# Attention turns in 64-row halves at the end of a step, and a feed-forward transpose by VectorE and DMA

**Trace summary.** The page is one execution under the profiler, slowest core; times in us unless marked ns, Lnnn a source line. Parts: engine busy times, 40 slices in busy tenths (PEclk is TensorE's granted clock), DMA queues, the critical chain, the costliest instruction groups (busy, mean ns, idle before and its releaser), DMA issues. The chain is left out here.

```text
span 2288.6 us, 40244 instructions
## 1 busy us (share of the span) xinstructions
PE 2263.8 (99%) x15394; PEld 1402.5 (61%) x15394; DVE 1739.0 (76%) x3768; ACT 1629.3 (71%) x3087; POOL 200.9 (9%) x237
## 2 busy tenths in 40 slices
PE   8999999999999999999999999999999999999998
PEld 4555555555555556555555555554588888888887
DVE  8898998888999897888989898996435444554543
ACT  4677888899999898989988899999723323332332
POOL 3211100011000102000010211001100000000000
PEclk9999999999999999999999999999999999999999
DMA  3110001100000200000020000205500000000000
GB/s 101 32 26 16 5 20 40 38 20 20 20 20 1 58 20 20 19 20 19 1 56 19 20 20 19 77 1 189 161 2 10 1 10 10 10 1 10 10 1 19
DMA packets 40035, 66.48 MB, mean 29 GB/s; under 512 B 9376, under 2 KB 19488, under 8 KB 38432
## 3 DMA queue, kind: packets, MB, share of 16 engines
q1 hardware_dynamic: 35136, 52.35, 8.2%
q0 software_dynamic: 4704, 11.53, 1.7%
HBM read 28.20 MB, written 4.19 MB: 14 GB/s over the span
## 5 line engine op out<-in xcount | busy, mean ns | idle before, releaser
L720 ACT ACTIVATE PR<-bank 128x512 f32<-128x512 f32 (+1 forms) x2176 | 1094.0, 593 | 71.2 <-PE bank L1067 67.8
L810 DVE TENSOR_REDUCE pm<-bank 128x1 f32<-128x512 f32 x1422 | 921.0, 685 | 130.9 <-PE bank L1041 112.0
L1084 PE MATMUL bank<-PR,V 128*17 128x512 f32 (+3 forms) x4608 | 553.3, 562 | 0.3 <-POOL PR L618 0.3
L1466 PE MATMUL bank<-e_hid,e_h_sb 128*128 128x512 f32 x2048 | 466.2, 390 | 0.0
L1062 PE MATMUL bank<-MR,ones 64*128 64x512 f32 (+3 forms) x2304 | 458.8, 385 | 0.9 <-DVE pm L810 0.3
L1466 PEld LDWEIGHTS bank<-e_hid,e_h_sb 128*128 128x128 f32 x2048 | 384.0, 188 | 80.9 <-DVE e_hid L1329 1.5
L1281 ACT ACTIVATE e_tmp<-bank,scales 128x512 f32<-128x512 f32 x128 | 88.3, 690 | 330.2 <-PE bank L1466 330.0
L1062 PEld LDWEIGHTS bank<-MR,ones 64*128 64x128 f32 x2304 | 235.0, 185 | 77.4 <-ACT PR L720 41.3
L813 DVE CUSTOM_DVE_ANT_0 bank<-bank,below 128x256 f32<-128x256 f32 (+3 forms) x512 | 240.2, 514 | 34.5 <-PE bank L1041 33.0
L705 ACT ACTIVATE mx_sb<-bank 128x512 f32<-128x512 f32 x370 | 221.3, 598 | 60.4 <-PE bank L1041 54.5
L805 DVE TENSOR_REDUCE pm<-mx_sb 128x1 f32<-128x512 f32 x370 | 250.3, 677 | 1.0 <-ACT mx_sb L705 0.8
(11 more groups left out here) (139 smaller groups left out, 1736.4 us busy)
## 6 DMA issues: line engine op xcount, KB each, us to landing
xnT<-in_h_dram SPq DMA_DIRECT2D x8, 1024.0 KB, 4.9
KA<-qk_hi SPq DMA_DIRECT2D x88, 64.0 KB, 2.2
KA<-qk_lo SPq DMA_DIRECT2D x88, 64.0 KB, 2.2
QX<-qk_hi SPq DMA_DIRECT2D x80, 64.0 KB, 2.2
QX<-qk_lo SPq DMA_DIRECT2D x80, 64.0 KB, 2.2
xres<-in_x_dram SPq DMA_DIRECT2D x8, 512.0 KB, 8.1
e_h_sb<-in_h_dram POOLq DMA_DIRECT2D x2, 2048.0 KB, 11.1
e_h_sb<-in_h_dram POOLq DMA_DIRECT2D x1, 4096.0 KB, 23.6
```

The source lines that it names most:

```text
L720: act.activation(PR[:, s % NPB, h, off:QB], ring_bank("score", s, h)[:, off:QB], ACT.Exp).then_inc(exp_done, 1)
L810: dve.reduce_max(pm[:, B % 2, i, a, p, 1 + c:2 + c], bank[:, :], AX.X).then_inc(mx_done, 1)
L1084: last = pe.matmul(ACC[32 * h:32 * h + VW, q:QB], V[:, v_tile(B, tile), GH * (B // NJ % 2) + h, :], PR[:, s % NPB, h, at:at + QB - q], sta ...
L1466: last = pe.matmul(RING[(4 + n) % NR][:, :], w[:, c, P * o:P * (o + 1)], hid[:, (T + layer) % 2, part, c, :], start=(c == 0 and part == 0) ...
```

**Old kernel.**

- time, median of 3: 2289.11 us (2288.85 to 2290.13)
- the profiled execution: 2290.18 us
- its span, first to last instruction: 2288.6 us
- TensorE, matmuls busy: 2263.8 us, 99%
- TensorE, weight loads busy: 1402.5 us, 61%
- VectorE busy: 1739.0 us, 76%
- ScalarE busy: 1629.3 us, 71%
- GpSimd busy: 200.9 us, 9%
- TensorE's granted clock, mean share of full speed: 0.997
- DMA packets: 40035 (under 512 B: 9376)

**Task.**

```python
x = L0_attn_x                                        # (1, 4096, 256)
x = _layernorm(x + attention(x, gamma, beta, w_qkv))  # causal softmax(q k^T / 4) v on a layernormed x
h = silu((x @ w1.T) * s1) * ((x @ w2.T) * s2)         # 256 -> 1024
h = gelu((h @ h1.T) * s_h1)                           # 1024 -> 1024
h = gelu((h @ h2.T) * s_h2)                           # 1024 -> 1024
x = _layernorm(x + (h @ w3.T) * s3)                   # 1024 -> 256
```

**Patch.** Attention: `maxT` and `acc` become one operation, `turn`, at the place in the step where they stood one after the other. It takes two banks. Each of the old 128x128 turns becomes two 64x64 ones, one in each row half of the array and into its own bank; the left half of a bank takes the maxima, the right half the accumulator. The accumulator comes first. The maxima are turned by a matmul with an identity of type fp32r in place of a float32 transpose. ScalarE copies each half out by itself, so four copies of half the size stand for two. The bank model has new lengths, so banks are handed round in another order.

Feed-forward: the turn by TensorE, and VectorE's second normalised copy for it, go away. VectorE turns the normalised tokens within blocks of 32x32, and 32 DMAs for each block of tokens, issued by SyncE, put these blocks in their places. The normalisation moves from hidden unit 9 to hidden unit 5, and the split of the turned tokens in two parts from after hidden unit 15 to after hidden unit 14.

```diff
-LENGTHS = {"qk": (1900, 1100), "v": (1900, 500), "maxT": (600, 500), "acc": (600, 400), "direct": (1750, 1200)}
+LENGTHS = {"qk": (1900, 1100), "v": (1900, 500), "turn": (460, (690, 170)), "direct": (1750, 1200)}
+BLOCK = 32
+NORM_AT, SPLIT_AT = 5, 14
...
-            turns.setdefault(START[B] - MAX_AHEAD + 1, []).append(("maxT", B))
+            turns.setdefault(START[B] - MAX_AHEAD + 1, []).append(("turn", B))
...
-                turns.setdefault(START[B] - MAX_AHEAD + 1, []).append(("acc", B - 2))
...
-        after.setdefault(START[NB - 1] + 1, []).append(("acc", NB - 2))
+        after.setdefault(START[NB - 1] + 1, []).append(("turn", NB))
...
-            def copy_max(B):
-                act.wait_ge(mt_ready, B + 1)
+            def copy_max(B, a):
+                act.wait_ge(mt_ready, 2 * B + a + 1)
                 if B >= NM:
                     act.wait_ge(st_ready, st_count(START[B - NM + 1] - 1, GH - 1))
-                act.activation(MR[:, B % NM, :], ring_bank("maxT", B)[:, :], ACT.Copy).then_inc(mrow_done, 1)
+                row = MR[:, B % NM, :].rearrange("k (i a q) -> k a i q", i=TI, a=2)
+                act.activation(row[:, a, :, :], ring_bank("turn", B, a)[:, 0:QB // 2].rearrange("k (i q) -> k i q", i=TI),
+                               ACT.Copy).then_inc(mrow_done, 1)
...
-                turned = ring_bank("acc", B)[:, :].rearrange("p (i h w) -> p i h w", i=TI, h=GH)
-                act.activation(sums[:, :, :, :], turned[:, :, :, 0:VW], ACT.Copy).then_inc(sums_done, 1)
+                turned = ring_bank("turn", B + 2, a)[:, QB // 2:QB].rearrange("p (i h w) -> p i h w", i=TI, h=GH // 2)
+                act.activation(sums[:, :, GH // 2 * a:GH // 2 * (a + 1), :], turned[:, :, :, 0:VW], ACT.Copy)\
+                   .then_inc(sums_done, 1)
...
-            def transpose_max(B):
-                ring_free("maxT", B)
-                pe.wait_ge(mneg_done, B + 1)
-                for i in range(TI):
-                    last = pe.transpose(ring_bank("maxT", B)[:, P * i:P * (i + 1)], mneg[:, i, :].bitcast(fp32),
-                                        ident[:, :])
-                last.then_inc(mt_ready, 1)
+            def turn(B):
+                for a in range(2):
+                    ring_free("turn", B, a)
+                if B >= 2:
+                    pe.wait_ge(acc_done, B - 1)
+                    for i in range(TI):
+                        for a in range(2):
+                            last = pe.transpose(ring_bank("turn", B, a)[:, QB // 2 + HALF * i:QB // 2 + HALF * (i + 1)],
+                                                acc_sb[rows(a), P * i:P * (i + 1)], ident[rows(a), rows(a)])
+                            if i == TI - 1:
+                                last.then_inc(at_ready, 1)
+                if B < NB:
+                    pe.wait_ge(mneg_done, B + 1)
+                    for i in range(TI):
+                        for a in range(2):
+                            last = pe.matmul(ring_bank("turn", B, a)[:, HALF * i:HALF * (i + 1)], mneg[rows(a), i, :],
+                                             ident_r[rows(a), rows(a)], start=True, stop=True)
+                            if i == TI - 1:
+                                last.then_inc(mt_ready, 1)
...
-            def transpose_acc(B):
-                ring_free("acc", B)
-                pe.wait_ge(acc_done, B + 1)
-                for i in range(TI):
-                    last = pe.transpose(ring_bank("acc", B)[:, P * i:P * (i + 1)], acc_sb[:, P * i:P * (i + 1)],
-                                        ident[:, :])
-                last.then_inc(at_ready, 1)
...
+                def move(T):
+                    sp.wait_ge(x1_turned, T)
+                    if T >= 2:
+                        sp.wait_ge(x1t_lo, EC * (T - 1))
+                    source = turned[:, :].rearrange("a (i f r q) -> a r i f q", i=TI, f=EC, r=NT)
+                    target = x1_rows[:, :, :].rearrange("a f (i c q) -> a c i f q", i=TI, c=NT)
+                    for c in range(NT):
+                        for r in range(NT):
+                            for f in range(EC):
+                                sp.dma_start(target[BLOCK * r:BLOCK * (r + 1), c, :, f, :],
+                                             source[BLOCK * c:BLOCK * (c + 1), r, :, f, :]).then_inc(x1_moved, 16)
+                move(1)
                 for T in range(NB - 1):
                     sp.wait_ge(o_done, T + 1)
                     sp.dma_start(out_v[T, :, :, :], y[:, :, :]).then_inc(stored, 16)
+                    if T + 2 < NB:
+                        move(T + 2)
...
                 def copy_x1T(T):
                     for f in range(EC):
-                        act.wait_ge(x1t_ready, EC * (T - 1) + f + 1)
-                        act.activation(x1T[:, 0, f, :], TB[f][:, :], ACT.Copy).then_inc(x1t_hi, 1)
+                        act.wait_ge(x1_moved, moved(T))
+                        act.activation(x1T[:, 0, f, :], x1_rows[:, f, :], ACT.Copy).then_inc(x1t_hi, 1)
...
                 def x1_normalise(T):
...
-                    for i in range(TI):
-                        dve.tensor_scalar(y[:, i, :], tokens(T)[i], mv[:, i, 0:1], rstd[:, i, :],
-                                          ALU.subtract, ALU.mult).then_inc(x1_done, 1)
                     for i in range(TI):
                         own = tokens(T)[i]
                         dve.tensor_scalar(own, own, mv[:, i, 0:1], rstd[:, i, :],
                                           ALU.subtract, ALU.mult).then_inc(x1_kept, 1)
+                    dve.wait_ge(x1_kept, TI * (T + 1))
+                    if T >= 2:
+                        dve.wait_ge(x1_moved, moved(T - 1))
+                    dve.transpose(turned[:, :], xres[:, TI * T:TI * (T + 1), :].rearrange("p i e -> p (i e)"))\
+                       .then_inc(x1_turned, 1)
...
-                        if n == 9 and T < NB - 1:
+                        if n == NORM_AT and T < NB - 1:
                             x1_normalise(T + 1)
-                    if T < NB - 1:
-                        x1T_low(T + 1)
+                        if n == SPLIT_AT and T < NB - 1:
+                            x1T_low(T + 1)
...
-                    if T < NB - 1:
-                        transpose_x1(T + 1)
```

More of the change, by code:

```diff
@@ L51 @@
 FIRST = 4
+BLOCK = 32
+NORM_AT, SPLIT_AT = 5, 14
 ROOT_BITS = float(0x5F3759DF)
 NEWTON = 3
-COPIED = ("norm", "qk", "v", "maxT", "acc", "acc_copy")
+COPIED = ("norm", "qk", "v", "turn", "acc_copy")
 INTRO_QK = 2
@@ L148, in __init__ @@
         self.ops += [("x1_turn",), ("av", len(STEPS) - 2), ("av", len(STEPS) - 1), ("acc_copy", NB - 1),
-                     ("first", 0), ("acc", NB - 1), ("out", NB - 1)]
+                     ("first", 0), ("turn", NB + 1), ("out", NB - 1)]
         self.ops += [("first", n) for n in range(1, FIRST)]
@@ L188, in take @@
             nonlocal now
-            kept = {("acc", NB - 1): FIRST, ("x1_turn", 0): 2, ("x1_turn", 1): 2}.get(use, 0)
+            kept = {("turn", NB + 1): FIRST, ("x1_turn",): 2}.get(use[:-1], 0)
             n = use[1] if use[0] == "first" else min(range(kept, NRING), key=lambda n: back[n])
@@ L232, in take_banks @@
                 now += 910
-            if op[0] in LENGTHS:
+            if op[0] == "turn":
+                taken = [take(op + (a,)) for a in range(2)]
+                now += LENGTHS["turn"][0]
+                for n, length in zip(taken, LENGTHS["turn"][1]):
+                    by_scalar(n, now + 195, length)
+            elif op[0] in LENGTHS:
                 n = take(op)
@@ L251, in intro @@
         ops += first[:half] + [("direct", 1, 0)] + first[half:] + [("rowmax", 0), ("neg", 0)]
-        ops += [("stat", c) for c in range(4, NJ)] + [("direct", 1, 1), ("norm", 2), ("direct", 1, 2), ("maxT", 0),
+        ops += [("stat", c) for c in range(4, NJ)] + [("direct", 1, 1), ("norm", 2), ("direct", 1, 2), ("turn", 0),
                 ("direct", 1, 3), ("qk", 2), ("v", 0)] + second + [("inverse", 2)]
@@ L289, in count @@
         self.bank, self.former = self.take_banks()
[L290 to L293, removed]
+        self.order = {kind: [op[1] for op in self.ops if op[0] == kind] for kind in ("qk", "v", "turn", "norm")}
+        for kind, first, end in (("qk", INTRO_QK, NB), ("v", 0, NU), ("turn", 0, NB + 2)):
+            assert self.order[kind] == list(range(first, end)), kind
 PLAN = Schedule()
@@ L368, in attend @@
         mneg = sb("mneg", [P, TI, P], fp32r)
+        ident_r = sb("ident_r", [P, P], fp32r)
         below = sb("below", [P, QB])
@@ L727, in copy_acc, with copy_sums @@
                 if B >= 1:
-                    act.wait_ge(at_ready, B)
+                    act.wait_ge(at_ready, 2 * B)
                 act.activation(acc_sb[:, :], ACC[:, :], ACT.Copy).then_inc(acc_done, 1)
-            def copy_sums(B):
-                act.wait_ge(at_ready, B + 1)
+            def copy_sums(B, a):
+                act.wait_ge(at_ready, 2 * B + a + 1)
```

(64 more changed lines are left out.)

**Forecast.** TensorE, running without waits, bounds the feed-forward part; in attention ScalarE, busy nine tenths, limits what TensorE's saving brings. 2289.1 - 5.5 (feed-forward) - 6 (attention) = 2277.6 us, predicted as 2278 us, range 2265 to 2290 us.

**Effect.** Run time stayed within half a per cent, down by 0.19%.

The kernel after took 2285.27 us (median of 21 executions, 2284.81 to 2286.91), against 2289.72 us before (2288.85 to 2290.61, 21 executions on the same chip): a ratio of 0.9981, 95% interval 0.9975 to 0.9987, or 4.45 us less. The profiled execution took 2285.06 us, with a span of 2283.5 us. The forecast was 2278 us, with a range of 2265 to 2290 us.

A forecast was written before the change was run, and what follows sets the result against it.

The forecast's parts named there:

- 5.5 us off for the eight transposes per block: Feed-forward: TensorE no longer does eight transposes, 0.79 us a block; seven blocks make 5.5 us off the end.
- The DMAs in time: Feed-forward: tokens turned after hidden unit 5, read after unit 14, should land in time and cost nothing.
- 85 ns on each of 4096 pieces of 128 bytes: Feed-forward: each piece of a block's transfer priced at the queue's mean packet time, spread over 16 engines.
- 22 us for a block's tokens: Feed-forward: estimated time of one block's 4096 DMA pieces, spread over 16 engines.
- 33 us from the turn to the read: Feed-forward: nine hidden units, some 33 us, between turning the tokens and reading them.
- The forecast's rival: Feed-forward DMAs land late, 3 us per block, and ScalarE's copies eat attention's gain: about 2305 us; slower by over 0.2%: 0.13.
- its other half: Attention: ScalarE's extra copies eat attention's gain, within the case of about 2305 us.
- the net of 6 us that the forecast took for attention: Attention: counted gain of 6 us after ScalarE's extra copies, with some noise from the new bank order.
- 13 to 17 us less work on TensorE: Attention: sixteen half-size turns in pairs instead of eight save TensorE 13 to 17 us over 32 blocks.
- 3 to 6 us for ScalarE's two extra copies in each block: Attention: four copies in place of two cost ScalarE 0.1 to 0.2 us more per block, 3 to 6 us in all.
- 0.5 to 0.6 us: Attention: estimated TensorE time for one block's sixteen half-size turns, against 1.03 us for the eight before.

**Why the prediction was right about the feed-forward part and wrong about attention.**

The forecast was 2278 us, 11 us less than before; measured were 4.45 us less. The direction and the range held, the size did not: it was some two and a half times too large. The whole gain came from the feed-forward part, so the right direction owes nothing to what was said of attention.

**The feed-forward part: right.** The prediction took 5.5 us off for the eight transposes per block that TensorE no longer does, because TensorE has no waits there. The trace shows 6.2 us, 0.88 us in each of seven blocks: 0.79 us for the transposes and about 0.08 us because the last layer's matmuls also go a little faster (7.63 us for 64 where they took 7.71).

**The DMAs in time: right, by a wrong sum.** The prediction put 85 ns on each of 4096 pieces of 128 bytes and came to 22 us for a block's tokens. That the transfer took about as long is chance. From 1660 to 1705 us, a window with one block's transfer, the queue's 4608 packets took 7.5% of 16 engines' time, which is 54 us, or 12 ns a packet. What takes the time is the issue: 0.60 us (the median) for each of 32 DMAs, 21 us from the first to the end of the last. The queue in this window, in the kernel after:

```profile
q1 hardware_dynamic: 4608, 0.53, 7.5%
```

The instructions that write or read the tile `e_turned` in the same kernel (times in ns, minimum, median and maximum, then the first and the last start):

```profile
L1257 SPq DMA_DIRECT2D e_x_rows<-e_turned x224: 585/601/1457, 1674.8 to 2177.7; - x112
L1357 DVE STREAM_TRANSPOSE e_turned<-xres x7: 1245/1245/1246, 1673.5 to 2155.8; 128x1024 f32<-128x1024 f32 x7
...
DMA to landing us min/median/max: 1.8/1.8/3.0
```

The first block's transfer runs from 1674.8 us to about 1697, and ScalarE reads the result at 1703.3 us, so some 6 us are to spare; in the other six blocks it was about 4 us. The forecast had 33 us from the turn to the read, where these rows have 30 (1673.5 to 1703.3). The forecast's rival, in which the DMAs take a microsecond or more each and land too late, did not come about; its other half, that ScalarE's extra work eats attention's gain, did, though not for that reason alone. The Trainium skill, on the page "DMA: Bandwidth & Descriptors" (section "Why small descriptors are slow (HBM only)"), says that transfers from SBUF to SBUF do not suffer the penalty that small pieces have with HBM. No run here moves pieces of this size to or from HBM, so none tests it; the queue's 85 ns a packet in the kernel before are a mean over packets of 1,490 bytes in the mean (52.35 MB in 35136), and are no price for a piece of 128 bytes.

**Attention: wrong.** The step that failed is the net of 6 us that the forecast took for attention: 13 to 17 us less work on TensorE, less 3 to 6 us for ScalarE's two extra copies in each block. (These terms give 7 to 14 us by themselves; the step down to 6 had no number behind it.) Measured with the attention change alone, the kernel took 2291.58 us against 2290.00: 1.6 us more, or no change within its interval. Two things were off in it.

First a size: the turns take TensorE 0.67 us per block from matmul to matmul, not 0.5 to 0.6, so 0.36 us per block or 11 us were freed, not 13 to 17. Counted from weight load to weight load, as the forecast counted the 1.03 us, it is 0.80 us against 1.02, or 7 us in 30 blocks, because the first loads now run under the matmuls before them. The small turns are not 64x64: each has 64 rows by 128 columns, so each of the 16 weight loads still brings 128 columns. And only the accumulator's turns became shorter. In the middle of attention its eight took 0.22 us (643.31 to 643.53) where the four took 0.53 (643.43 to 643.96, with some 0.1 us of pause at their end), while the maxima's eight, matmuls with an fp32r identity, took 0.44 us (643.53 to 643.97) where the four had taken 0.49 (642.94 to 643.43). A pair of the maxima's half turns came every 0.11 us, as a full one had. What of this is the type and what the kind of instruction was not tried.

Second, and this is the main cause: the prediction took TensorE's gain and ScalarE's extra work as two terms of one sum. They are two parallel paths to the next exponential, and only the later one counts. Before, TensorE's path was the later by only 0.16 us (1.63 against 1.47 us after the turn's first matmul), so at most 0.16 us of what TensorE saved (0.36 us, or 0.22 by the loads) could be had. And the change lengthened ScalarE's path, its copies one after another, by 0.27 us, to 1.74 us, which is where the exponential now starts. The copy of the maxima starts 0.87 us after the turn's first matmul where it was 0.70, since it must wait until the accumulator's turns and its own are done; the other 0.10 us is four copies for two. Not all of the first 0.17 us is a loss. In the 20 blocks where ScalarE makes a relay copy just before (of a bank of scores, into SBUF, for VectorE), 0.09 us of it is only the mark, because the turn's first matmul now comes 0.19 us ahead of the relay copy where it was 0.10. Counted from the relay copy, the copy of the maxima starts at 0.66 us where it was 0.59, and ScalarE's path is 0.17 us longer, 1.53 us against 1.36: as much as TensorE's path was before (1.52), so these blocks gain nothing. In the other ten ScalarE sat idle until the turns were done, and nine of them lost 0.11 to 0.16 us, counted from the turn's first matmul.

The runs bear this out. Holding the copy of the maxima back in the kernel before, with TensorE's work untouched, cost 8.4 us; taking 0.33 us per block from TensorE alone gained only 5.7 us; splitting the copies alone cost nothing (-0.3 us), since it stayed within the 0.16 us of room. In the kernel after, leaving out one of the two copies of the sums gained 4.4 us, and separate banks for maxima and accumulator, maxima first, gained 4.3 us, although they hold four banks instead of two. With these the copy of the maxima starts 0.49 us after the relay copy, where the shared banks had 0.66.

The Trainium skill names the constraint, on the page "PSUM — Partial Sum Buffer" (section "PSUM bank collisions raise a hardware error"): TensorE writing and ScalarE reading the same bank and the same 32 partitions at once is an error, so the two are to be ordered by bank and group of 32 partitions, and not by address. By that rule, packing both kinds of data into each bank takes away the overlap of copy and turn. The kernel keeps to it by its semaphores, so no run here tests the error itself; the trace shows the overlap gone, with the copy of the maxima starting 0.03 us after the last turn ends.

What stays open: the 10 us that 30 held copies should have cost were 8.4, and 5.7 us came where 4.8 were expected. Such differences of one or two microseconds were not traced; the new order of banks, which the change and the run with four banks also bring, was not timed by itself. The two runs that gained on the kernel after do not separate ScalarE's time from the banks either: without the copy, and with banks apart, a bank also comes free sooner, and in the kernel after TensorE waits for such a bank (0.46 us at 645.06 us). That ScalarE's time is the main part rests on the starts of the exponentials, which moved by 0.15 us in each of 30 blocks, directly behind the last copy, where the copy was left out.

**What to carry to other kernels.**

Where two engines meet before a third step, write down both paths from the same mark, one that the change does not move, and compare their ends; a saving on one is worth at most its lead over the other. Before packing two results into one PSUM bank, ask who could have been reading the one while the other was written. In a stage that truly runs on one engine without a wait, as here the feed-forward part, what that engine no longer does comes off the time (0.88 us a block here, for 0.79 us of transposes).

**What the runs showed of the hardware.**

- A DMA of 16 KB in 128-byte pieces from SBUF to SBUF cost 0.60 us of the issuing engine's time and landed 1.8 us after its issue; its packets took about 12 ns each, while the queue's mean in the kernel before was 85 ns, for packets of 1,490 bytes in the mean.
- A 32x32 block turn of 128x1024 float32 on VectorE took 1.245 us.
- Cutting a 128x128 transpose into two of 64 rows by 128 columns in the two row halves gave 0.67 us for the sixteen small turns, against 1.03 us for eight full ones: a saving of a third, not of half. A pair of float32 transposes came every 0.06 us, a pair of matmuls with an fp32r identity every 0.11 us, and a full float32 transpose every 0.11 us.
- ScalarE's copy of 512 columns takes 0.60 us, two of 256 columns 0.66 us together, the copy of 272 columns 0.39 us and two of 136 columns 0.47 us together: a split copy costs 0.06 to 0.08 us more.
